# Attention: where the queries less their maxima are summed, and the order of the key tiles

**Profile.** How to read it: one execution, slowest core, us unless ns; L and a number is a source line. 1 busy time by engine, 2 the same in 40 slices (tenths; PEclk the granted TensorE clock), 3 DMA queues, 4 the chain that set the end, 5 groups by cost and what they waited for, 6 DMA issues and landing times. The chain is left out here.

```text
span 2498.2 us, 40581 instructions
## 1 busy us (share of the span) xinstructions
PE 1884.3 (75%) x12452; PEld 1086.7 (43%) x12453; DVE 1748.9 (70%) x2390; ACT 1260.0 (50%) x2426; POOL 1075.7 (43%) x1388
## 2 busy tenths in 40 slices
PE   3788888874209999213799898999988888666995
PEld 2466666674105555112333333333333333444774
DVE  3377777785709999456988888988888886442443
ACT  2688888872102222010466666666666666411442
POOL 2388888891453333553333233323322221236442
PEclk8789898985659999656899999999999999768998
DMA  6232233225011111115455445545554441201124
GB/s 195 70 98 94 93 91 92 94 89 179 29 43 34 35 35 36 44 39 185 144 169 167 147 147 161 158 137 159 159 159 134 136 132 54 70 24 54 55 58 130
DMA packets 262890, 257.86 MB, mean 103 GB/s; under 512 B 22809, under 2 KB 213082, under 8 KB 262458
## 3 DMA queue, kind: packets, MB, share of 16 engines
q1 hardware_dynamic: 243962, 233.68, 30.6%
q0 software_dynamic: 8384, 17.25, 2.2%
q10 hardware_dynamic: 10368, 4.72, 0.7%
HBM read 151.69 MB, written 103.90 MB: 102 GB/s over the span
## 5 line engine op out<-in xcount | busy, mean ns | idle before, releaser
L2149 ACT ACTIVATE at_prob<-at_T 128x512 f32<-128x512 f32 x1024 | 555.5, 595 | 315.6 <-PE at_T L2063 224.5
L2211 DVE TENSOR_REDUCE at_part<-at_S 128x2 f32<-128x1024 f32 x512 | 616.3, 1221 | 11.0
L374 POOL TENSOR_TENSOR all_XN<-mb_h,mb_Crep 128x1024 f32<-128x1024 f32 x128 | 301.3, 2366 | 73.9 <-DVE mb_h L571 67.7
L2135 PE MATMUL at_AC<-at_prob,a_Vg 128*32 128x512 f32 x2048 | 272.7, 604 | 0.3 <-ACT at_prob L2149 0.2
L2063 PE MATMUL at_T<-all_ident,a_slab 128*128 128x128 f32 x1408 | 224.7, 286 | 0.0
L2209 DVE TENSOR_TENSOR at_S<-at_S,a_slab 128x400 f32<-128x400 f32 (+4 forms) x320 | 153.0, 478 | 82.7 <-PE at_S L2037 63.8
L2063 PEld LDWEIGHTS at_T<-all_ident,a_slab 128*128 128x128 f32 x1408 | 148.8, 141 | 79.9 <-issue 79.9
L1176 POOL TENSOR_TENSOR e_hid<-e_t,e_sl 128x512 f32<-128x512 f32 x72 | 91.1, 1265 | 191.3 <-ACT e_sl L1149 191.3
L467 ACT ACTIVATE mb_ub<-mb_uT,mb_BT 128x256 f32<-128x256 f32 x352 | 149.2, 496 | 38.6 <-DVE mb_uT L535 38.6
L1951 POOL TENSOR_TENSOR a_slab<-a_slab,at_qe 128x32 f32<-128x32 f32 x128 | 31.4, 246 | 314.3 <-DMA a_slab<-skew 309.8
L696 PE MATMUL mb_Y<-all_ident,all_XN 128*128 128x128 f32 x1024 | 146.4, 296 | 26.4 <-POOL all_XN L374 26.1
(11 more groups left out here) (284 smaller groups left out, 3937.7 us busy)
## 6 DMA issues: line engine op xcount, KB each, us to landing
skew<-at_qe SPq DMA_DIRECT2D x128, 400.0 KB, 3.1
a_slab<-skew SPq DMA_DIRECT2D x128, 400.0 KB, 3.6
mb_Crep<-mamba_bc SPq DMA_DIRECT2D x128, 256.0 KB, 3.1
mb_Brep<-mamba_bc SPq DMA_DIRECT2D x40, 256.0 KB, 3.6
a_Q<-qk_parts SPq DMA_DIRECT2D x64, 96.0 KB
a_KL<-qk_parts SPq DMA_DIRECT2D x64, 96.0 KB
a_KR<-qk_parts SPq DMA_DIRECT2D x64, 96.0 KB
qk_parts<-at_parts SPq DMA_DIRECT2D x24, 256.0 KB
```

Of the source, the lines that this page charges most:

```text
L374: pool.tensor_tensor(hc[:, t % NK, :, :], h[:, t % NH, :, :], Crep[:, t % NC:t % NC + 1, :].broadcast_to([P, C, W]), ALU.mult).then_inc(s[ ...
L2135: last = pe.matmul(AC[STRIP * h:STRIP * (h + 1), :], Vg[:, x // 2 % 2, kt, h, :], prob[:, (32 * x + 4 * p + h) % NPROB, :], start=(p == 0) ...
L2149: nc.scalar.activation(prob[:, g % NPROB, :], T[:, m % 3, :], ACT.Exp).then_inc(s["t_done"], 1)
L2211: dve.tensor_reduce(part[:, q % 2, half, h:h + 2], S[:, n % 2, :, :], AX, ALU.max, negate=True).then_inc(s["s_done"], 1)
```

**Timings so far.**

| | us |
|---|---|
| median of 3 runs | 2503.79 |
| lowest and highest | 2499.03, 2503.91 |
| profiled execution, its own time | 2499.89 |
| span of the profiled execution | 2498.2 |

**Task.**

```python
q, k, v = proj(Wq, bq), proj(Wk, bk), proj(Wv, bv)         # 16 heads of 8
attn = jnp.einsum('bhld,bhrd->bhlr', q, k) * scale
dist = jnp.clip(jnp.arange(L)[None, :] - jnp.arange(L)[:, None], -LEFT, RIGHT) + LEFT   # LEFT 64, RIGHT 8
rel = jnp.einsum('bhld,lrd->bhlr', q, dist_emb[dist]) * scale
attn = jax.nn.softmax(attn + rel, axis=-1)
out = jnp.einsum('bhlr,bhrd->bhld', attn, v)
```

**Modification.** Three things change. TensorE itself adds the queries to the turned maxima, by one more matmul per tile with the 16-bit identity as weights (the eight turning matmuls then leave the sum open), and ScalarE copies the sum from `S` to `Qm`. The copy stands in ScalarE's order behind the exponentials of beat 4; the slot of `S` that it empties is waited for by the score of beat 5. The key tiles of a block, which before had the banded five first, come with and without a band in turn. The transposes of a band's right-hand piece take the 8 keys that can differ from zero in place of 128.

```diff
     def tile_order(x):
-        return (0, 1, 2, 3, 4, 5, 6, 7) if x % 2 == 0 else (3, 4, 5, 6, 7, 0, 1, 2)
+        return (0, 1, 5, 2, 6, 3, 7, 4) if x % 2 == 0 else (3, 4, 5, 0, 6, 1, 7, 2)
+
+    def banded(x, step):
+        near = [(qt, tile_order(x)[step // 4] - (x % 2 * LT + qt) + 1) for qt in range(LT)]
+        return [(qt, d) for qt, d in near if 0 <= d <= 2]

     def last_banded(n):
         x, qt = n // 4, n % 4
-        return ("T", x, 4 * min(qt + 1 + x % 2, 4) + 3)
+        return ("T", x, max(step for step in range(32) if qt in dict(banded(x, step))))
...
+        def read(eng, n):
+            key = s_keys[n]
+            if key[0] == "M":
+                eng.wait_ge(s["Qm_ok"], key[1] + 1)
+            else:
+                eng.wait_ge(s["s_done"], d_place[key] + 1)
...
                 def add_band(x, step):
-                    kt = tile_order(x)[step // 4]
-                    for qt in range(LT):
-                        d = kt - (x % 2 * LT + qt) + 1
-                        if 0 <= d <= 2:
-                            at = slab[:, (4 * x + qt) % NSLAB, step % 4, d * P:(d + 1) * P]
-                            last = pe.matmul(T[:, t_place["T", x, step] % 3, qt * P:(qt + 1) * P], at, ident[:, :],
-                                             is_transpose=True, start=False, stop=True, skip_group_check=True)
+                    for qt, d in banded(x, step):
+                        keys = RIGHT if d == 2 else P
+                        at = slab[:, (4 * x + qt) % NSLAB, step % 4, d * P:d * P + keys]
+                        last = pe.matmul(T[0:keys, t_place["T", x, step] % 3, qt * P:(qt + 1) * P], at, ident[:, :],
+                                         is_transpose=True, start=False, stop=True, skip_group_check=True)
...
                     if maxima is not None:
                         x, n = maxima[1], s_place[maxima]
                         pe.wait_ge(s["max_ok"], 16 * (x + 1))
-                        pe.wait_ge(s["s_done"], n - 1)
+                        read(pe, n - 2)
                         for tile in range(2):
                             for qt in range(LT):
-                                last = pe.matmul(S[:, n % 2, tile, qt * P:(qt + 1) * P], nm[:, qt, tile, :],
-                                                 ident16[:, :], start=True, stop=True, skip_group_check=True)
+                                pe.matmul(S[:, n % 2, tile, qt * P:(qt + 1) * P], nm[:, qt, tile, :],
+                                          ident16[:, :], start=(qt == 0), stop=False, skip_group_check=True)
+                            at = slice(x % 2 * W, x % 2 * W + W)
+                            last = pe.matmul(S[:, n % 2, tile, :], ident16[:, :], Q[:, x // 2 % 2, tile, at], start=False,
+                                             stop=True, skip_group_check=True)
                         last.then_inc(s["s_ok"], 1)
...
-                            pe.wait_ge(s["s_done"], n - 1)
+                            read(pe, n - 2)
                         score(x, i, S[:, n % 2, :, :]).then_inc(s["s_ok"], 1)
...
-                            if step < 20:
+                            if banded(x, step):
                                 add_band(x, step + k).then_inc(s["t_ok"], 1)
...
             def _(act):
                 for t in span:
...
                         nc.scalar.activation(prob[:, g % NPROB, :], T[:, m % 3, :], ACT.Exp).then_inc(s["t_done"], 1)
+                    if maxima is not None:
+                        x, n = maxima[1], s_place[maxima]
+                        if x >= 2:
+                            act.wait_ge(s["t_ok"], t_place["T", x - 2, 31] + 1)
+                        act.wait_ge(s["s_ok"], n + 1)
+                        nc.scalar.activation(Qm[:, x % 2, :, :], S[:, n % 2, :, :], ACT.Copy).then_inc(s["Qm_ok"], 1)
...
             def _(dve):
...
-                    if maxima is not None:
-                        x, n = maxima[1], s_place[maxima]
-                        at = slice(x % 2 * W, x % 2 * W + W)
-                        if x >= 2:
-                            dve.wait_ge(s["t_ok"], t_place["T", x - 2, 31] + 1)
-                        dve.wait_ge(s["s_ok"], n + 1)
-                        dve.tensor_tensor(Qm[:, x % 2, :, :], S[:, n % 2, :, :], Q[:, x // 2 % 2, :, at], ALU.add
-                                          ).then_inc(s["s_done"], 1)
```

More of the change, by code:

```diff
@@ L1902, in attention @@
         names = ("s_ok", "s_done", "t_ok", "t_done", "band_ok", "least_ok", "max_ok", "av_ok", "acc_ok", "rd_ok",
-                 "fill_ok", "slab_ok", "v_ok", "parts_ok", "parts_out")
+                 "fill_ok", "slab_ok", "v_ok", "parts_ok", "parts_out", "Qm_ok")
         s = {n: sem(n) for n in names}
@@ L1907, in attention @@
         q_in, k_in = [sem(f"q_in{k}") for k in range(2)], [sem(f"k_in{k}") for k in range(2)]
+        s_keys = list(s_place)
+        d_place = {key: k for k, key in enumerate(key for key in s_keys if key[0] != "M")}
+        def read(eng, n):
[4 more added lines that the diff above has]
+                eng.wait_ge(s["s_done"], d_place[key] + 1)
         def count_parts(b, j):
@@ L1978, in queries @@
                     if y >= 2:
-                        sp.wait_ge(s["s_done"], s_place["M", 2 * y - 3] + 1)
+                        sp.wait_ge(s["s_ok"], s_place["M", 2 * y - 3] + 1)
                     if y >= 4:
@@ L2097, in _ @@
                         if step == 0:
-                            pe.wait_ge(s["s_done"], s_place["M", x] + 1)
+                            pe.wait_ge(s["Qm_ok"], x + 1)
                         if m >= 2:
@@ L2142, in _ @@
                 for t in span:
-                    saved, projection, distance = beats.saved(t), beats.projection(t), beats.distance(t)
+                    saved, projection = beats.saved(t), beats.projection(t)
+                    maxima, distance = beats.maxima(t), beats.distance(t)
                     for key in beats.turned_scores(t):
@@ L2176, in _ @@
                 for t in span:
-                    score, maxima, result = beats.score(t), beats.maxima(t), beats.result(t)
-                    if maxima is not None:
-                        x, n = maxima[1], s_place[maxima]
-                        at = slice(x % 2 * W, x % 2 * W + W)
-                        if x >= 2:
-                            dve.wait_ge(s["t_ok"], t_place["T", x - 2, 31] + 1)
-                        dve.wait_ge(s["s_ok"], n + 1)
-                        dve.tensor_tensor(Qm[:, x % 2, :, :], S[:, n % 2, :, :], Q[:, x // 2 % 2, :, at], ALU.add
-                                          ).then_inc(s["s_done"], 1)
+                    score, result = beats.score(t), beats.result(t)
                     if result is not None:
@@ L2190, in _ @@
                         if x:
-                            dve.wait_ge(s["s_done"], s_place["O", x - 1] + 1)
+                            dve.wait_ge(s["s_done"], d_place["O", x - 1] + 1)
                         v = S[:, n % 2, 0, :].rearrange("p (t h c) -> p t h c", t=LT, h=GROUP)
@@ L2213, in _ @@
                         if i % 4 == 3:
-                            dve.wait_ge(s["s_done"], n + 1)
+                            dve.wait_ge(s["s_done"], d_place[score] + 1)
                             if q >= 2:
@@ L2218, in _ @@
                                               ).then_inc(s["least_ok"], 1)
-                dve.wait_ge(s["s_done"], len(s_place))
+                dve.wait_ge(s["s_done"], len(d_place))
 def attention_output(nc, X, O, OT, ident, weights):
```

**Outcome.** The kernel now needs 2.1% more time.

The changed kernel takes 2554.02 us (median of 4 runs, 2549.99 to 2556.58), the kernel before 2503.3 us: 1.0207 times as long, 95% interval 1.0190 to 1.0223. That is 51 us, in a program in which 32 blocks of attention changed.

A forecast was written before the change was run, and what follows sets the result against it. TensorE was taken to bound the attention at full clock. Per block, 2.2 + 0.5 - 1.5 - 0.1 = 1.1 us at most, taken as 0.6, or 20 us over 32 blocks: 2522 us, between 2488 and 2550 us.

The forecast's parts named there:

- TensorE sets the pace: In the attention TensorE, busy 90.89 us of 100 against VectorE's 86.00, was taken as the limit at the full granted clock.
- The gap: Before the score of beat 5, TensorE idles 2.2 us per block while ScalarE does two exponentials, then the copy.
- most of the wait for VectorE's maxima goes away: TensorE's 1.0 us per block wait for maxima mostly goes; with all of the 0.7 us Qm wait, 1.5 us saved.
- the sum, 0.6 us per block and so 20 us: Net loss per attention block, gap and added matmuls less savings: at most 1.1 us, taken as 0.6, 20 us over 32 blocks.
- The halving from 1.1 to 0.6 us: Per block, the loss was cut from 1.1 to 0.6 us, as VectorE would have held TensorE for part of the gap.
- The forecast for the other side: If VectorE limits the band-free stretches, 0.7 us per block is won, giving 2480 us; faster by over 0.2% had chance 0.25.

**Why the prediction had the direction and missed the size.**

The main cause: ScalarE makes the copy that frees a score buffer only behind two exponentials which themselves wait for TensorE, so TensorE stands idle for about 2.0 us in every block, and behind most of these gaps (20 of the 28 between 1230 and 2100 us) its granted clock falls to half. With the copy put ahead of the exponentials, and nothing else changed, the kernel takes 2495.4 us in place of 2554.02 us, and a block of attention 29.07 us in place of 31.22. Of these 2.15 us, 0.99 are the clock and 1.16 the wait in the profiled executions (0.7 and 1.2 us by the medians): eight idle-time matmuls whose product is thrown away leave the copy where it is, hold the clock at 1.00 and bring the block to 30.23 us, the kernel to 2532.01 us.

Point by point:

- That TensorE sets the pace, so that VectorE's 1.22 us per block are worth little: it held as far as it was tested. With the sum moved and the copy well placed a block takes 29.07 us; with the sum still on VectorE and the same order of tiles it takes 28.95 us. VectorE lost 1.22 us of work per block, and nothing came of it: TensorE got the two added matmuls (379 ns each by their median) and waits for ScalarE's copy 0.48 us per block even then. That TensorE alone sets the pace is not shown: with the new order of tiles and the sum on VectorE, TensorE is busy for 775.09 and VectorE for 777.95 us of 870.
- The gap, forecast as 2.2 us per block from the order of ScalarE's work: right. It measured 57.0 us in 28 waits, 2.04 us each, in the changed kernel's trace from 1230 to 2100 us, where the wait for VectorE's sum before was 22.0 us in 30 waits, 0.73 us each.
- That most of the wait for VectorE's maxima goes away: too much. In those 870 us it fell from 30.8 to 16.1 us, which is from 1.04 to 0.58 us per block, while the wait for exponentials rose from 16.6 to 24.3 us.
- The step that failed is the sum, 0.6 us per block and so 20 us: it had no term for the clock. The trace of before showed 1.00 in the attention, and I took it for given; but the gap that I forecast is itself what brings it down. The mean granted clock there fell from 1.00 to 0.96. Measured, the change is 1.91 us per block: 0.92 us at a steady clock (30.23 less 29.31, with the gap filled) and 0.99 us for the clock. At the steady clock the kernel took 2532.01 us, inside the forecast range of 2488 to 2550 us; it is the clock that carries it out of the range, to 2554.02 us. The halving from 1.1 to 0.6 us, for the part of the gap that would have been lost anyway, was too much as well: 0.92 is nearer to the full sum, and so is the difference of the medians, 2532.01 less 2499.17 us or 1.0 us per block.
- The forecast for the other side, 2480 us if VectorE was the limit in the stretches without a band, did not come true as a whole, but a part of its reason held: the order in turn with the narrow transposes, without the moved sum, takes 2489.32 us, 0.4% less than before.

The terms, each from one execution, close: from 29.31 us per block, order and narrow transposes give 0.36 us (28.95), the sum moved with the copy in a good place costs 0.12 us (29.07; too little to tell from scatter), the late copy costs 1.16 us of waiting (30.23) and 0.99 us of clock (31.22).

On the clock the trace shows two levels: stretches at 1.00, and right behind some of the gaps stretches at 0.50, for example 1582 to 1584 us, with TensorE busy throughout; half of 2.4 GHz is 1.2 GHz. The Trainium skill, "TensorE: Matmul & The Clock Gate", section "What's actually happening", says the same: a gate passes the full clock of 2.4 GHz or half of it, the throttled state is the default, and activity releases it. This case's trace agrees with the two levels, 1.00 and 0.50.

**What to carry to other kernels.**

When work moves to an engine with room to spare, look at where it lands in that engine's order: what stands ahead of it there, and whether that in turn waits for the engine which needs the result. A forecast of a new gap in TensorE's work is not complete with the gap's own length; ask what the granted clock does behind it, and price the work behind the gap at half speed as well. A cheap test tells the two apart: fill the gap with work that nobody needs, and see whether the time falls.

**What the runs showed of the hardware that was not expected.**

- Gaps of about 2 us, in a TensorE that was busy for 759.96 of 870 us (87%; 783.49 us, 90%, before), were enough to halve its clock for some microseconds: behind the gap that ended at 1611.01 us, the clock read 0.59 and 0.56 in the next two stretches of 2 us from 1612 on, and 1.00 again from 1616 on.
- Not each gap does it: of two gaps of 2.09 us, the one that ended at 1580.34 us was followed by 0.50, the one that ended at 1643.28 us was not. Between 1230 and 2100 us the clock fell behind 20 of 28 gaps of 1.98 to 2.09 us in the changed kernel, and behind 9 of 29 of 2.09 us with the old order of the key tiles. With the new order and the sum left on VectorE it fell behind one wait of 30, the one of 2.31 us, the others being no longer than 1.54 us. What tells the gaps of 2 us apart was not settled, nor why the new order of the key tiles, which with the narrow transposes is a gain while VectorE makes the sum, goes with a lower clock (0.96 against 0.98) when the copy comes late.
- Eight matmuls whose product nobody reads made the kernel faster, by 22 us of 2554.
